# Expert weights refilled by halves, and expert products one expert ahead, in an eight-core transformer block

**Trace summary.** The page is one execution under the profiler, slowest core; times in us unless marked ns, Lnnn a source line. Parts: engine busy times, 40 slices in busy tenths (PEclk is TensorE's granted clock), DMA queues, the critical chain, the costliest instruction groups (busy, mean ns, idle before and its releaser), DMA issues.

```text
span 728.5 us, 16266 instructions; the slowest of 8 cores (715.0 to 728.5 us)
## 1 busy us (share of the span) xinstructions
PE 615.1 (84%) x6545; PEld 448.2 (62%) x6553; DVE 398.7 (55%) x941; ACT 276.4 (38%) x524; POOL 244.0 (33%) x345
## 2 busy tenths in 40 slices
PE   5999897899969999799989888999968975655666
PEld 4777775777854768677777657888756432222224
DVE  2778976887855205677657746888663321111112
ACT  1454543546534132555544224564723321111110
POOL 2156456414946121444343232221025321111111
PEclk9999999999999999999999978999987996676668
DMA  7990000000030000000000009700154799999981
GB/s 206 283 325 14 1 1 1 2 1 2 1 117 1 1 0 1 1 3 2 3 2 2 3 7 300 273 1 3 42 190 140 229 331 349 344 345 340 341 320 65
DMA packets 12217, 83.65 MB, mean 115 GB/s; under 512 B 3408, under 2 KB 4816, under 8 KB 7376
## 3 DMA queue, kind: packets, MB, share of 16 engines
q1 hardware_dynamic: 8272, 80.65, 33.2%
q0 software_dynamic: 2560, 1.06, 0.6%
q10 hardware_dynamic: 1312, 0.92, 0.5%
HBM read 79.99 MB, written 1.05 MB: 111 GB/s over the span
## 4 chain that ended last, share of the span: by engine, by line
PE 50%; DMA 18%; DVE 12%; issue 9%; ACT 6%; POOL 4%; ACTq 0%; another core or an unknown queue 0%; SPq 0%; DVEq 0%; POOLq 0%
DMA weights_early<-in_experts 10%; DMA expert_slot<-in_experts 6%; PE ps L1347 4%; PE ps L1901 4%; PE ps L1890 4%; PE ps L891 4%; PE ps L957 3%; PE ps L965 3%; DVE nm L1180 3%; PE ps L1006 2%; PE ps L2120 2%; PE ps L1293 2%; ACT wide L1492 2%; PE ps L2141 2%; PE ps L1375 2%
## 5 line engine op out<-in xcount | busy, mean ns | idle before, releaser
L2224 DVE COPY groups<-ps 128x256 f32<-128x256 f32 x32 | 13.6, 424 | 118.1 <-PE ps L2141 112.0
L2088 POOL DMA_DIRECT2D o_all<-groups x64 | 32.1, 506 | 121.6 <-DVE groups L2224 121.6
L957 PEld LDWEIGHTS ps<-kT,qm 32*128 32x128 f32 x768 | 47.8, 190 | 20.7 <-issue 20.7
L957 PE MATMUL ps<-kT,qm 32*128 32x128 f32 x768 | 57.1, 288 | 0.0
L965 PE MATMUL ps<-const,probs 128*128 128x128 f32 x384 | 52.4, 281 | 5.4 <-ACT probs L1087 5.2
L1087 ACT ACTIVATE probs<-probs 128x1024 f32<-128x1024 f32 x48 | 49.6, 1056 | 17.9 <-DVE probs L1185 17.9
L307 POOL TENSOR_TENSOR veps<-mv,const 128x1 f32<-128x1 f32 x48 | 10.1, 211 | 131.3 <-DVE mv L302 130.8
L965 PEld LDWEIGHTS ps<-const,probs 128*128 128x128 f32 x384 | 44.7, 145 | 9.6 <-ACT probs L1087 8.0
L1140 ACT COPY probs<-ps 128x1024 f32<-128x1024 f32 x48 | 47.5, 1031 | 4.5 <-PE ps L965 4.0
L1180 DVE TENSOR_REDUCE nm<-ps 128x8 f32<-128x1024 f32 x32 | 38.9, 1215 | 9.5 <-PE ps L957 9.4
L2185 ACT COPY wide<-ps 128x256 f32<-128x256 f32 x32 | 11.9, 372 | 76.7 <-PE ps L2120 72.1
(11 more groups left out here) (289 smaller groups left out, 1442.5 us busy)
## 6 DMA issues: line engine op xcount, KB each, us to landing
weights_early<-in_experts SPq DMA_DIRECT2D x12, 2048.0 KB, 28.0
expert_slot<-in_experts SPq DMA_DIRECT2D x7, 2048.0 KB, 34.6
wide<-in_experts SPq DMA_DIRECT2D x3, 2048.0 KB, 34.0
weights_mid<-in_experts SPq DMA_DIRECT2D x3, 2048.0 KB, 36.3
after_slot<-in_experts SPq DMA_DIRECT2D x3, 2048.0 KB, 40.0
groups_slot<-in_experts SPq DMA_DIRECT2D x3, 2048.0 KB, 42.4
weights_early<-in_weights SPq DMA_DIRECT2D x1, 2377.5 KB, 25.9
weights_early<-in_weights SPq DMA_DIRECT2D x1, 2180.0 KB, 17.5
```

Of the source, the lines that this page charges most:

```text
L957: last = pe.matmul(ps[:, g, j * P:(j + 1) * P], qm[rows, s, j % 2, j // 2, :], kT[rows, s, j // 2 % KEY_TILES[a], :], start=False, stop=Tr ...
L2088: eng.dma_start(o_all[CT * t + e:CT * t + e + 1, :, :], o_part[CT * t:CT * t + NB, i:i + 1, :])\
```

**Old kernel.**

- median of three runs: 730.9 us (727.34 to 737.56)
- profiled execution: its own time: 730.7 us
- span of its slowest core, to which the page belongs: 728.5 us
- spans of all cores: 715.0 to 728.5 us
- TensorE busy over the span: 615.1 us (84%)
- read from HBM: 79.99 MB

**Task.**

```python
logits = jnp.einsum('bsd,ed->bse', x, gate_w) + gate_b
probs = jax.nn.softmax(logits, axis=-2)
vals_t, idx_t = jax.lax.top_k(probs.transpose(0, 2, 1), K)       # E, K = 32, 8
...
merged = jnp.einsum('bked,bke->bed', tok, vals)
ones = jnp.ones(merged.shape[:-1] + (1,), merged.dtype)
h = jnp.einsum('bei,eih->beh', jnp.concatenate([merged, ones], -1), w1)
h = jax.nn.gelu(h, approximate=False)
o = jnp.einsum('bej,ejo->beo', jnp.concatenate([h, ones], -1), w2)
out_tok = jnp.einsum('beo,bke->bkeo', o, vals).reshape(b, K * E, d)
out = jnp.zeros_like(x).at[jnp.arange(b)[:, None], flat_idx].add(out_tok)
```

**Modification.**

1. The refill of a slot is split in two transfers of 1 MB. The first matrix of expert e goes out as soon as `up` of expert e - 10 is done (`h_done`), the second once `down` of it is (`e_done`). Before, only the last expert came in two transfers, and both waited for `e_done`. SyncE issues them as first(e + 1), second(e), in turn.
2. Second halves take two semaphores in turn, and SyncE issues second(e) only when second(e - 2) has landed.
3. TensorE and ScalarE run `up` one expert ahead of `down` and not two, for all experts alike; `down` of experts 10 to 31 waits for its second half.
4. From step 27 on, TensorE has three extra 128 x 128 matmuls ahead of `down` and five behind `turn` (`keep_clock`, whose results are not used); the twelve behind the loop are there before and after.

```diff
-        last_loaded = sem("last_loaded")
+        second_loaded = [sem(f"second_loaded{i}") for i in range(SECONDS)]
...
         def load_expert(sp, e):
             i = e % len(slots)
-            if e >= len(slots):
-
-                sp.wait_ge(S["e_done"], e - len(slots) + 1)
-            elif e == len(slots) - 1:
+            if e == len(slots) - 1:
...
-            if e == NE - 1:
-                sp.dma_start(slots[i][:, 0:KT * FE], A["experts"][e][:, 0:KT * FE]).then_inc(expert_loaded[i], 16)
-                sp.dma_start(slots[i][:, KT * FE:EXPERT], A["experts"][e][:, KT * FE:EXPERT]).then_inc(last_loaded, 16)
-                return
             sp.dma_start(slots[i], A["experts"][e]).then_inc(expert_loaded[i], 16)
+
+        def load_first(sp, e):
+            i = e % len(slots)
+            sp.wait_ge(S["h_done"], e - len(slots) + 1)
+            sp.dma_start(slots[i][:, 0:KT * FE], A["experts"][e][:, 0:KT * FE]).then_inc(expert_loaded[i], 16)
+
+        def seconds_before(e):
+
+            return (e - len(slots)) // SECONDS
+
+        def load_second(sp, e):
+            i, done = e % len(slots), second_loaded[(e - len(slots)) % SECONDS]
+            sp.wait_ge(S["e_done"], e - len(slots) + 1)
+
+            wait(sp, done, 16 * seconds_before(e))
+            sp.dma_start(slots[i][:, KT * FE:EXPERT], A["experts"][e][:, KT * FE:EXPERT]).then_inc(done, 16)
...
-            for e in range(NE):
-                if e + len(slots) < NE:
-                    load_expert(sp, e + len(slots))
+            load_first(sp, len(slots))
+            for e in range(len(slots), NE):
+                if e + 1 < NE:
+                    load_first(sp, e + 1)
+                load_second(sp, e)
...
-            for e in range(-2, NE):
+            for e in range(-1, NE):
                 step(e, e % 2)
...
             def down(e, s):
...
-                if e == NE - 1:
-                    pe.wait_ge(last_loaded, 16)
+                if e >= len(slots):
+                    pe.wait_ge(second_loaded[(e - len(slots)) % SECONDS], 16 * (seconds_before(e) + 1))
...
-                if expert_exists(e + 2) and e + 2 < NE - 1:
-                    up(e + 2, s)
+                if expert_exists(e + 1):
+                    up(e + 1, 1 - s)
                 if BIAS_AT <= e < BIAS_AT + NB // 2:
                     second_bias(e - BIAS_AT)
+                if e >= NE - 5:
+                    keep_clock(pe, 6, 3)
                 if expert_exists(e):
                     down(e, s)
                 if expert_exists(e + 1):
                     turn(e + 1, 1 - s)
-                if e + 2 == NE - 1:
-                    up(e + 2, s)
+                    if e >= NE - 5:
+                        keep_clock(pe, 6, 5)
             over_experts(pe, step)

-            keep_clock(pe, 0, 12)
+            keep_clock(pe, 6, 12)
```

More of the change, by code:

```diff
@@ L61, in flamingo_program @@
     PARTS_KEPT = 4
+    SECONDS = 2
     CT = 32
@@ L2192, in step @@
             def step(e, s):
-                if expert_exists(e + 2) and e + 2 < NE - 1:
-                    keep(e + 2, s)
                 if expert_exists(e + 1):
+                    keep(e + 1, 1 - s)
                     gelu(e + 1, 1 - s)
-                if e + 2 == NE - 1:
-                    keep(e + 2, s)
                 if expert_exists(e):
```

**Predicted.** The prediction took the DMA engines to bound the kernel from 570 us on; 5 + 8 - 3.5 was put at about 10 us less, so 720.5 us. It expected 720 us, range 713 to 729.

**After the run.** Change in run time: -1.3%.

| | before | after |
|---|---|---|
| median of the runs | 730.6 us | 720.4 us (718.7 to 720.9) |
| ratio, with its 95% interval | | 0.987 (0.983 to 0.991) |
| profiled execution: its own time | 730.7 us | 720.0 us |
| span of its slowest core | 728.5 us (core 4) | 718.1 us (core 2) |
| spans of all cores | 715.0 to 728.5 us | 709.9 to 718.1 us |

On a second chip the same pair gave 727.4 and 720.2 us (719.6 to 722.2), ratio 0.991 (0.989 to 0.993).

The account below looks back on a forecast made before the run.

Parts of the forecast that it names:

- What bounds the stage: Expert stage from 570 us on: DMA engines bound it, share 1.00 and 1.01, with TensorE busy 59.72 of 100 us.
- The start, 5 us: Start of the expert stream: first half of expert 10 goes after the first up; gain 5 us, less up to 0.5.
- The stream, 1 us longer: Expert stream: 1 MB transfers with about three in flight may leave it less full; 1 us taken off.
- The strongest case against: Stream: waiting for second(e - 2) lets DMA engines run dry; 10% less over 139 us costs 14 us, ending at 735 us.
- The tail, 8 us less 1 for the landing: After the last byte: only the down of expert 31 waits for the last half; gain 8 us, less about 1.
- The eight extra matmuls, 1 us lost: Last steps: about 2 to 4 us more TensorE work per expert, not quite fitting at clock 0.5; 1 us off.

**Why the prediction was right.**

The main cause, shown: the DMA engines set the time of the expert stage, and the change moves both ends of that bound while leaving its length almost alone. On the slowest core of each profile, the stream began 8.7 us after the first product before and 3.1 us after; it took 138.9 and then 140.2 us; from its last byte to the last down product there were 7.8 and then 1.8 us; the rest was 12.1 us both times. That is 5.6 - 1.3 + 6.0 = 10.3 us, beside a measured 730.6 to 720.4 us. With the loads in halves put into the kernel before, and nothing else, the stage took 159.1 us (median over the cores) where it had 165.5 us before and has 157.2 us with the whole change; these are profiles from more than one chip. In time that kernel took 721.6 us, in one execution, beside 726.8 and 729.9 us for the kernel before on the same chip.

- **What bounds the stage.** The forecast took the transfers as the bound, by a DMA share of 1.00 to 1.01 against TensorE's 60%. This held. The Trainium skill, page "DMA: Bandwidth & Descriptors", section "Specifications", puts what HBM gives one core at about 358 GB/s; the traces agree, with 343 GB/s before and 342 after over the same 100 us, 4% under it, and 338 to 344 GB/s on the slowest core in every variant that was profiled.
- **The start, 5 us.** The forecast had the first half go at the end of the first up and not of the first down. This held: on the slowest cores the first down had ended at 567.8 us before, and the first up ended at 562.9 us after. The stream itself began 5.6 us earlier on the slowest core and 4.5 us by the medians. When the first halves were made to wait for the down again, on a second chip, the kernel took 724.0 us instead of 720.2 us, so the early start is worth 3.8 us there, about half of the 7.2 us that the change gained on that chip.
- **The stream, 1 us longer.** It was 0.6 us longer by the medians and 1.3 us on the slowest core. The strongest case against was 14 us lost because a second half waits until the one before the last has landed. That wait did govern the loads: from the third on, every second half of the changed kernel was issued 0.06 to 0.09 us after the second half two before it had landed, on every core. SyncE's waits show the change, first before, then after (who waits, for what: us in total, times, longest; L2081 is the issue of a refill and waits for a down, L87 the wait for a landed half, of which 20 over all slots add up to 104 us):

```profile
SPq L2081 <- PE ps L2141: 102.9, 21, 19.7
```

```profile
SPq L87 <- DMA weights_early<-in_experts: 40.8, 8, 5.5
```

  But the loss didn't come: the share stayed at 1.00 with four to five transfers of 1 MB issued and not yet landed (about seven of 2 MB before). A refill's time from issue to landing fell from 46 to 47 us to 12 to 14 us because less stood ahead of it. The Trainium skill, page "DMA: Bandwidth & Descriptors", section "Why a DMA increments its semaphore by 16 and not by 1", wants one semaphore per transfer in flight, because two that share one can fill its count together. The change follows this with two semaphores and their wait; no run here shared one, but the traces show that the wait cost no bandwidth.
- **The tail, 8 us less 1 for the landing.** The forecast had down 28 to up 31 of the kernel before ahead of the last down once the last byte was there, and only the landing of the last half after the change: 7 us gained. It was 6.0 us on the slowest core and 4.1 us by the medians. The direction and the reason were right, the size was not, for two reasons. First, the landing, taken at 1 us: 1.7 us lie between the fall of the rate at 704.2 us and the landing at 705.9 us, nearly all of the 1.8 us that are left. Second, the 8 us were read from one core. In the kernel before, the tail was 5.2 to 5.4 us on the cores 0, 1, 2 and 5 and 6.3 to 7.8 us on the four others. The chain of core 0 of the kernel before shows it (start us, us, what; L2129 is turn, L2120 up, L2141 down), with the down of expert 29 at 1.07 us and that of expert 30 at 1.03 us:

```profile
699.58 1.46 PE ps L2120 x16
...
704.32 1.07 PE ps L2141 x16
705.39 0.37 PE ps L2129 x2
705.76 1.00 PE ps L2120 x16
706.76 1.03 PE ps L2141 x16
...
709.13 1.11 PE ps L2141 x16
```

  On core 4, from which the 8 us came, the granted clock was 0.50 (1.2 GHz) from 704 to 713 us, and the down of expert 29 took 1.94 us:

```profile
705.00 1.93 PE ps L2120 x16
...
710.22 1.94 PE ps L2141 x16
```

  From the start of the up of expert 30, the first row of each, to the last down, core 0 took 9.55 us and core 4 11.35 us (716.35 - 705.00). So about 1.8 of the 2.5 us between their tails were clock; the rest is that on core 4 the last byte came 0.7 us sooner behind that up. A time is that of the slowest core, and here the slowest core had a long tail; on the second chip the whole gain was 7.2 us.
- **The eight extra matmuls, 1 us lost.** Here the forecast saw a cost and missed the larger gain. The cost is hardly there: the last eight stand between the last turn (ended at 704.21 us) and the last down (706.00), but that down needs the last half, which landed at 705.9 us: issued at 696.33 us, it took 9.6 us. Over the cores the last down began 0.1 to 0.6 us after the landing, 0.1 by the median, so the cost there is at most 0.5 us and nothing on the slowest core. The gain: without all the extra matmuls the changed kernel took 723.5 us on another chip and its stage 160.6 us instead of 157.2 us. The down products take 1.93 us instead of 1.08, and twelve more matmuls further on take 4.51 us and hold up the last ones. Not all of the 3.4 us is this, as 1.1 us of it is a longer stream (141.0 and 139.9 us), and on the chip of that run the stream was as long (140.9 us) in a kernel that had the extra matmuls and whose first halves waited for the down. What is left is 0.5 us ahead of the last down and 1.4 us behind it, about 2 us. The Trainium skill, page "TensorE: Matmul & The Clock Gate", section "What's actually happening", has an idle array at 1.2 GHz and a busy one at 2.4 GHz; the traces agree, with 0.50 granted on core 4 of the kernel before from 700 to 707 us, where TensorE waited for loads and was busy 3.58 of 7.00 us, and 1.00 on the slowest core of the changed kernel from 690 to 700 us, where it was busy 7.04 of 10.00 us.
- **The new order of the products.** It was no term of the sum, and without the extra matmuls it is worth nothing that shows: with the halves and the old order (up two experts ahead) the stage took 159.1 us, and with the new order 160.6 us, both on one chip. Beside the extra matmuls the old order was not run.

The sum of the forecast, 5 + 8 - 3.5, is 9.5 us and not 10; from the 730.9 us known then it gives 721.4 us, where the forecast wrote 720.5. It met the measured 10.2 us in part by luck. A start that was 1 us better than its term and an extra cost that didn't come made up for a tail that was taken 1 us too long on the slowest core and 3 us too long for the median one. The clock gain of about 2 us was no term at all. By the medians over the cores the stage gained 8.3 us, and on the second chip the kernel 7.2 us.

**What to carry to other kernels.**

When a stream of transfers fills the DMA engines, only three times count: when its first transfer can go, whether it runs dry, and what must still be computed once the last byte is there. Splitting a load at the point where its parts are used helps at both ends, since the first part's room comes free earlier and the last part has the least work behind it. Matmuls that only hold the clock up pay where the engine waits for data anyway (about 2 us here); in a chain that never waits, the same ones made the tail longer (9.0 instead of 5.9 us, on two chips). Before taking a tail's length from the slowest core, read its granted clock beside another core's.

**What the runs showed of the hardware that was not expected.**

- The cores of one execution differ in clock at the same point of the program: in the kernel before, the down product of expert 29 took 1.07 us on core 0 and 1.94 us on core 4, and the tail was 5.3 and 7.8 us.
- Transfers of 1 MB, four to five of them issued and not yet landed, moved 342 GB/s, as much as transfers of 2 MB with about seven issued and not yet landed (343 GB/s).
- The last transfer's semaphore came about 1.6 us after the rate of the stream had fallen off, before as after the change; a product that needs the last byte waits for that too.
- A stream that started 4.3 us later was 2.5 us shorter on one chip (136.7 and 139.2 us) and equally long on another (140.9 us, beside 141.0 and 140.8). The runs don't say why.
